# Routed experts: TensorE's tiles without a loop, and the last 48 rows of the inner width in two products

## What was changed

The TensorE program of the stage is written out for all 72 tiles, with constants in its waits; the register addresses of an expert's weights are computed ahead of the tile's first product. The other engines keep their loop. The 48 hidden columns 128 to 175 are written twice by VectorE, to columns 128 to 175 and 192 to 239 of the hidden tile, so that after the turn they lie on partitions 0 to 47 and 64 to 111. Of the second copy VectorE then makes the residue in place. The weights come from the host in two copies as well; in `dws` partitions 0 to 63 hold the residue of the weights and 64 to 127 their rounded part. One product over 128 partitions gives both cross terms, one over 48 the main term. Silu writes a tile of its own, `sl`.

```diff
@@ -853,10 +853,11 @@
         xg = m.sb("xg", [P, RX, D])
         xh, xl = (big[n][:, :, :].rearrange("p k (n d) -> p (k n) d", d=D) for n in ("xh", "xl"))
         hid = m.sb("hid", [P, R4, 2 * P])
-        hh, hl = m.sb("hh", [P, R4, 2 * P], F32R), m.sb("hl", [P, R4, 2 * P], F32R)
+        sl = m.sb("sl", [P, 2, IM])
+        hh, hl = m.sb("hh", [P, R4, 2 * P], F32R), m.sb("hl", [P, R4, P], F32R)
         yb = m.sb("yb", [P, R4, D])
-        draw = m.sb("draw", [IMR, E * D])
-        dwh, dwl = m.sb("dwh", [IMR, E * D], F32R), m.sb("dwl", [IMR, E * D], F32R)
+        draw = m.sb("draw", [P, E * D])
+        dwh, dws = m.sb("dwh", [P, E * D], F32R), m.sb("dws", [P, E * D], F32R)
         stage = m.sb("stage", [P, PIECES, P1W])
         own = m.sb("own", [P, 2 * NG * SUB, E])
         start = m.sb("start", [P, 2 * NG * SUB])
@@ -913,74 +914,67 @@
 
             @block.tensor
             def _(pe):
-                def turn_x(n, j):
-
-                    pe.wait_ge(x_in[j % RX], 16 * (n // UNROLL + 1) if isinstance(n, int) else j_turn(n, j))
-                    reach_then(pe, x_lo, n - 1, pe_passed)
+                def turn_x(n):
+
+                    pe.wait_ge(x_in[n % RX], 16 * (n // RX + 1))
                     for k in range(KD):
-                        last = pe.transpose(px[j % 2][:, k * P:(k + 1) * P], xg[:, j % RX, k * P:(k + 1) * P], ident[:, :])
+                        last = pe.transpose(px[n % 2][:, k * P:(k + 1) * P], xg[:, n % RX, k * P:(k + 1) * P], ident[:, :])
                     last.then_inc(x_turned, 1)
 
-                def j_turn(n, j):
-                    return (turn_of[0] + j // UNROLL + 1) * 16
-
-                def gate_up(n, j, expert):
+                def gate_up(n, weights):
                     pe.wait_ge(x_lo, n + 1)
-                    reach(pe, hu_done, n - 1)
                     for k in range(KD):
-                        last = mm3(pe, pg[j % 2][:, 0:2 * IM],
-                                   (xh[:, j % R4, k * P:(k + 1) * P], xl[:, j % R4, k * P:(k + 1) * P]),
-                                   tuple(a[:, bass.ds(expert * BLKM + k * 2 * IM, 2 * IM)] for a in (mh, ml)),
-                                   k == 0, k == KD - 1)
+                        last = mm3(pe, pg[n % 2][:, 0:2 * IM],
+                                   (xh[:, n % R4, k * P:(k + 1) * P], xl[:, n % R4, k * P:(k + 1) * P]),
+                                   weights[k], k == 0, k == KD - 1)
                     last.then_inc(gu_done, 1)
 
-                def turn_hidden(n, j):
+                def turn_hidden(n):
                     pe.wait_ge(hu_done, n + 1)
-                    reach_then(pe, h_lo, n - 1, pe_passed)
                     for k in range(2):
-                        last = pe.transpose(ph[j % 2][:, k * P:(k + 1) * P], hid[:, j % R4, k * P:(k + 1) * P], ident[:, :])
+                        last = pe.transpose(ph[n % 2][:, k * P:(k + 1) * P], hid[:, n % R4, k * P:(k + 1) * P], ident[:, :])
                     last.then_inc(h_turned, 1)
 
-                def down(n, j, expert):
+                def down(n, weights):
                     pe.wait_ge(h_lo, n + 1)
-                    reach(pe, y_taken, n - 1)
-                    out, s = py[j % 2][:, 0:D], j % R4
-                    mm3(pe, out, (hh[:, s, 0:P], hl[:, s, 0:P]),
-                        tuple(a[:, bass.ds(expert * BLKM + KD * 2 * IM, D)] for a in (mh, ml)), True, False)
-                    mm3(pe, out, (hh[0:IMR, s, P:2 * P], hl[0:IMR, s, P:2 * P]),
-                        tuple(a[:, bass.ds(expert * D, D)] for a in (dwh, dwl)), False, True).then_inc(y_done, 1)
-
-                turn_of = [0]
-
-                def body(i, first, last):
-                    turn_of[0] = i
-                    def word(turn):
-                        return nc.tensor.value_load(big["turn_experts"][0:1, bass.ds(turn, 1)],
-                                                    min_val=0, max_val=E ** UNROLL - 1)
-
-
-                    def expert(j):
-                        return words[int(j < 0)] // E ** (j % UNROLL) % E
-
-                    words = [word(i), None]
-                    for j, n in steps(i, first, last):
-                        if runs(j, 0, first, last):
-                            gate_up(n, j, expert(j))
-                        if runs(j, -2, first, last):
-                            turn_x(n + 2, j + 2)
-                        if runs(j, 2, first, last):
-                            if first and j == 2:
-                                pe.wait_ge(down_lo, 1)
-                            if not first and j == 0:
-                                words[1] = word(i - 1)
-                            down(n - 2, j - 2, expert(j - 2))
-                        if runs(j, 1, first, last):
-                            turn_hidden(n - 1, j - 1)
-
-                turn_x(0, 0)
-                turn_x(1, 1)
+                    out, s = py[n % 2][:, 0:D], n % R4
+                    mm3(pe, out, (hh[:, s, 0:P], hl[:, s, 0:P]), weights[0], True, False)
+                    pe.matmul(out, hh[:, s, P:2 * P], weights[1][1], start=False, stop=False, skip_group_check=True)
+                    pe.matmul(out, hh[0:IMR, s, P:2 * P], weights[1][0], start=False, stop=True,
+                              skip_group_check=True).then_inc(y_done, 1)
+
+                def word(turn):
+                    return nc.tensor.value_load(big["turn_experts"][0:1, turn:turn + 1], min_val=0, max_val=E ** UNROLL - 1)
+
+                def of_expert(e):
+
+                    at, rest = e * BLKM, e * D
+                    up = [tuple(a[:, bass.ds(at + k * 2 * IM, 2 * IM)] for a in (mh, ml)) for k in range(KD)]
+                    low = [tuple(a[:, bass.ds(at + KD * 2 * IM, D)] for a in (mh, ml)),
+                           (dwh[0:IMR, bass.ds(rest, D)], dws[:, bass.ds(rest, D)])]
+                    for both in up + low:
+                        for a in both:
+                            pe.lower_ap(a)
+                    return up, low
+
+                turn_x(0)
+                turn_x(1)
                 pe.wait_ge(hid_zero, 1)
-                over_turns(pe, body)
+                chosen = {}
+                for n in range(NT + 2):
+                    if n < NT:
+                        if n % UNROLL == 0:
+                            experts = word(n // UNROLL)
+                        chosen[n] = of_expert(experts // E ** (n % UNROLL) % E)
+                        gate_up(n, chosen[n][0])
+                    if n + 2 < NT:
+                        turn_x(n + 2)
+                    if n >= 2:
+                        if n == 2:
+                            pe.wait_ge(down_lo, 1)
+                        down(n - 2, chosen[n - 2][1])
+                    if 1 <= n <= NT:
+                        turn_hidden(n - 1)
 
             @block.scalar
             def _(act):
@@ -991,8 +985,8 @@
 
                 def silu(n, j):
                     act.wait_ge(gu_done, n + 1)
-                    reach(act, h_turned, n - R4 + 1)
-                    nc.scalar.activation(hid[:, j % R4, 0:IM], pg[j % 2][:, 0:IM], ACT.Silu).then_inc(s_done, 1)
+                    reach(act, hu_done, n - 1)
+                    nc.scalar.activation(sl[:, j % 2, :], pg[j % 2][:, 0:IM], ACT.Silu).then_inc(s_done, 1)
 
                 def split_hidden(n, j):
                     act.wait_ge(h_turned, n + 1)
@@ -1025,12 +1019,17 @@
 
                 def hidden(n, j):
                     dve.wait_ge(s_done, n + 1)
-                    V.tensor_tensor(hid[:, j % R4, 0:IM], hid[:, j % R4, 0:IM], pg[j % 2][:, IM:2 * IM],
+                    reach(dve, h_turned, n - R4 + 1)
+                    V.tensor_tensor(hid[:, j % R4, P + HALF:P + HALF + IMR], sl[:, j % 2, P:IM], pg[j % 2][:, IM + P:2 * IM],
+                                    ALU.mult)
+                    V.tensor_tensor(hid[:, j % R4, 0:IM], sl[:, j % 2, :], pg[j % 2][:, IM:2 * IM],
                                     ALU.mult).then_inc(hu_done, 1)
 
                 def split_hidden(n, j):
                     dve.wait_ge(h_hi, n + 1)
-                    V.tensor_tensor(hl[:, j % R4, :], ph[j % 2][:, 0:2 * P], hh[:, j % R4, :], ALU.subtract).then_inc(h_lo, 1)
+                    V.tensor_tensor(hl[:, j % R4, :], ph[j % 2][:, 0:P], hh[:, j % R4, 0:P], ALU.subtract)
+                    low = hh[HALF:P, j % R4, P:2 * P]
+                    V.tensor_tensor(low, ph[j % 2][HALF:P, P:2 * P], low, ALU.subtract).then_inc(h_lo, 1)
 
                 def take_y(n, j, i):
                     dve.wait_ge(y_done, n + 1)
@@ -1063,7 +1062,8 @@
                 dve.wait_ge(placed, 3)
                 V.tensor_tensor(big["place"][:, :], start[:, :], flat["rank"], ALU.add).then_inc(placed, 1)
                 dve.wait_ge(down_hi, 1)
-                V.tensor_tensor(dwl[:, :], draw[:, :], dwh[:, :], ALU.subtract).then_inc(down_lo, 1)
```

(10 more changed lines are left out.)

## What the kernel has to compute

```python
x = x + _L0_ffn_ref(_L0_cond_ref(x, ...), ...)
...
def _L0_ffn_ref(x, Wr, Wg, Wu, Wd):      # H = 256, I = 176, E = 8, K = 2
    ...
    g = jnp.einsum('bsh,ehi->besi', x, Wg)
    u = jnp.einsum('bsh,ehi->besi', x, Wu)
    h = jax.nn.silu(g) * u
    y = jnp.einsum('besi,eih->besh', h, Wd)
    return jnp.einsum('bse,besh->bsh', combine, y)
```

## The kernel as it stood

| what | us |
|---|---|
| median of 3 runs (1305.4 to 1311.0) | 1305.9 |
| the profiled execution's own time | 1309.1 |
| its span | 1307.3 |
| the stage of routed experts, first to last product, about | 520 to 717 |
| granted TensorE clock, 540 to 710 us, share of full speed | 1.00 |
| TensorE busy in 560 to 680 us, per 20 us | 19.2 |
| weights of the last 48 rows: load issued, first read | 510.67, 515.46 |
| VectorE, one subtraction of 128x256 / product of 128x176 | 0.42 / 0.34 |

### Profiler output for the unedited kernel

How to read it: one execution, slowest core, us unless ns; L and a number is a source line. 1 busy time by engine, 2 the same in 40 slices (tenths; PEclk the granted TensorE clock), 3 DMA queues, 4 the chain that set the end, 5 groups by cost and what they waited for, 6 DMA issues and landing times. The chain is left out here.

```text
span 1307.3 us, 19305 instructions
## 1 busy us (share of the span) xinstructions
PE 1196.3 (92%) x5842; PEld 956.0 (73%) x5843; DVE 705.8 (54%) x1533; ACT 442.4 (34%) x871; POOL 437.6 (33%) x454
## 2 busy tenths in 40 slices
PE   6999999999999973999999158999999999999997
PEld 5787878787787862878787136787878787878776
DVE  4436353443636346555555125767676767665653
ACT  4332323223232321333333124434343535343421
POOL 0213222232313222655552313434334343332222
PEclk9999999999999995999999578999999999999999
DMA  5010000001010002443442302020202020200010
GB/s 200 1 46 30 21 29 25 25 25 37 13 45 13 26 1 64 118 125 115 123 116 81 103 16 65 17 81 17 81 17 82 14 84 19 83 25 33 1 33 17
DMA packets 52147, 67.47 MB, mean 52 GB/s; under 512 B 5819, under 2 KB 44497, under 8 KB 52049
## 3 DMA queue, kind: packets, MB, share of 16 engines
q1 hardware_dynamic: 45569, 49.00, 11.8%
q0 software_dynamic: 6528, 17.83, 4.8%
HBM read 44.79 MB, written 22.02 MB: 51 GB/s over the span
## 5 line engine op out<-in xcount | busy, mean ns | idle before, releaser
L825 POOL TENSOR_TENSOR p_hl<-p_s,p_hh 128x512 fp32r<-128x512 f32 x64 | 84.1, 1315 | 351.4 <-ACT p_hh L583 351.4
L674 DVE TENSOR_TENSOR p_s<-p_s,p_pair 128x512 f32<-128x512 f32 x64 | 44.0, 687 | 151.3 <-ACT p_s L578 150.2
L1831 POOL TENSOR_TENSOR p_cl<-p_s,p_ch 128x512 fp32r<-128x512 f32 (+1 forms) x48 | 69.0, 1438 | 169.0 <-ACT p_ch L1545 169.0
L578 ACT ACTIVATE p_s<-p_pair 128x512 f32<-128x512 f32 x64 | 38.3, 598 | 233.7 <-PE p_pair L108 233.7
L1691 DVE TENSOR_TENSOR p_s<-p_s,p_pair 128x512 f32<-128x512 f32 (+1 forms) x96 | 65.2, 684 | 93.6 <-ACT p_s L1540 90.4
L1831 POOL TENSOR_TENSOR p_ml<-p_mx,p_mh 128x512 fp32r<-128x512 f32 (+1 forms) x48 | 66.5, 1387 | 111.7 <-ACT p_mh L1550 111.7
L106 PE MATMUL p_pair<-w_xl,w_wh 128*128 128x512 f32 x256 | 102.5, 400 | 0.0
L107 PE MATMUL p_pair<-w_xh,w_wl 128*128 128x512 f32 x256 | 101.6, 397 | 0.0
L108 PE MATMUL p_pair<-w_xh,w_wh 128*128 128x512 f32 x256 | 101.6, 397 | 0.0
L1540 ACT ACTIVATE p_s<-p_pair 128x512 f32<-128x512 f32 (+1 forms) x96 | 57.2, 596 | 107.1 <-PE p_pair L108 106.6
L1852 POOL DMA_INDIRECT w_xraw<-y,p_places x64 | 66.1, 1033 | 79.6 <-DVE p_xc L1646 66.3
(11 more groups left out here) (322 smaller groups left out, 3234.4 us busy)
## 6 DMA issues: line engine op xcount, KB each, us to landing
y<-p_yb SPq DMA_DIRECT2D x72, 128.0 KB, 1.7
p_stage<-w SPq DMA_DIRECT2D x36, 121.5 KB, 2.4
w_xraw<-xT SPq DMA_DIRECT2D x8, 512.0 KB, 3.6
h<-p_rows SPq DMA_DIRECT2D x8, 512.0 KB, 3.2
p_xc<-x SPq DMA_DIRECT2D x8, 512.0 KB, 4.5
x<-p_xc SPq DMA_DIRECT2D x8, 512.0 KB, 3.0
p_yo<-x SPq DMA_DIRECT2D x8, 512.0 KB, 3.9
out<-p_yo SPq DMA_DIRECT2D x8, 512.0 KB, 3.0
```

The source lines that it names most:

```text
L578: nc.scalar.activation(s[:, c % 2, :], pair[c % 2][0][:, :], ACT.Silu).then_inc(s_done, 1)
L674: nc.vector.tensor_tensor(s[:, c % 2, :], s[:, c % 2, :], pair[c % 2][1][:, :], ALU.mult).then_inc(h_done, 1)
L825: nc.gpsimd.tensor_tensor(hl[:, c % RING, :], s[:, c % 2, :], hh[:, c % RING, :], ALU.subtract).then_inc(h_lo, 1)
L1831: nc.gpsimd.tensor_tensor(out, a, b, ALU.subtract).then_inc(sem, 1)
```

## Measured

Run time stayed within half a per cent, down by 0.25%.

| what | before | after |
|---|---|---|
| median of 20 runs each, us | 1308.57 | 1305.42 |
| ratio, 95% interval | | 0.9975 (0.9963 to 0.9987) |
| the profiled execution's own time / span, us | 1309.1 / 1307.3 | 1305.4 / 1303.6 |
| first gate product of the routed experts | 520.21 | 521.24 |
| last down product | 718.90 | 709.93 |

The kernel became 3.1 us faster, a quarter of the forecast. The stage with the change gained more than that: the last stage begins 8.8 us earlier. The last stage itself, whose code is unchanged, then took 5.1 us longer.

What follows compares the result with a forecast made beforehand. The prediction took TensorE, busy almost without a break, to bound the routed experts, with a tile's chain barely binding after the change. Joins 6 plus tiles 12 minus start 5 gave 13 us less: 1293 us, between 1279 and 1303 us.

Steps and rivals of the forecast that it cites:

- What bounds the stage: Routed experts: TensorE is busy almost without a break, waiting for no engine; a tile's chain has 0.15 us in hand.
- The joins of the loop: Eight joins of TensorE's loop in the routed experts, 0.85 us a turn, mostly lost without the loop: about 6 us.
- The tile: Each of 72 routed-expert tiles falls by 0.1 to 0.3 us: 7 to 22 us in all, 12 likeliest.
- The start: Ahead of the first routed-expert tile: 2.7 times the weight bytes and one more VectorE pass, priced at 5 us.
- The strongest way to slower: Written-out instruction stream stalls 0.85 us every second tile: 31 us, ending at 1324 us; slower by over 0.5% had 0.09.

## Review

### Why the prediction was wrong

The forecast was 1293 us, 13 us less; measured were 3.1 us less. The main cause is that the way of the hidden rows over ScalarE and VectorE already set the length of a tile, and VectorE's second residue operation lengthened this way by 0.17 us. So the product taken from TensorE brought almost nothing, and the tile went from 2.53 to 2.52 us only. The change's two halves work against each other. TensorE's tiles written out, with three products as before, took the kernel from 1309.3 to 1292.0 us. The two products for the last 48 rows, put on top, brought it back to 1304.0 us in the same series (1305.4 us in the 20 runs of the change itself). By the traces 5.6 us of that lie in the longer stage, about 4 us in a stop of VectorE in the last stage, some 2 us in the later start of the stage and 1.4 us at the end of the kernel; that is about 13 us against the 12 us of the medians.

Step by step:

- **What bounds the stage.** The prediction said that TensorE waits for no other engine, and that the way from the turned hidden rows over ScalarE and VectorE back to the down product has 0.15 us in hand. This is the step that failed. The 0.15 us were the time from the residue's end to the start of the product that it releases. In the stage's tail, where TensorE has nothing else to do, the product starts exactly as late behind the turn (1.45 us) and the tile is exactly as long (2.53 us). TensorE's next turn waits in order behind this product, so the way was a closed loop as long as the tile, and had nothing in hand.
- **The joins of the loop, 6 us forecast.** Right in kind, too small: about 1.4 us each instead of the 0.85 us read from TensorE's listed waits. From the first turn of hidden rows to the last it was 191.2 us before, 11.6 us more than 71 tiles of 2.53 us; after, 181.3 us, 2.4 us more than 71 tiles of 2.52 us. The joins gave some 9 us.
- **The tile, 12 us forecast.** The forecast's own terms gave less: 0.12 us for the product, less the 0.03 us by which the longer way was to exceed its 0.15 us, are 6.5 us in 72 tiles; the rest of the 12 us had no row behind it. The third product did go, and the down products' time fell by 0.09 us where 0.12 us were forecast. VectorE's residue became two operations of 0.29 us in place of one of 0.42 us, as forecast. But with no slack the second counted in full: the tile went from 2.53 to 2.52 us, about 1 us in all. When the down product is moved one tile later, so that the way has slack, the same instructions take 2.35 us a tile and the kernel 1287.8 us; with three products there the tile is 2.47 us. The product was worth its 0.12 us, but only where the way isn't the limit. With TensorE's tiles written out, three products kept and no such slack, the tile is 2.46 us, as long as with it: there TensorE's own products are as much the limit.
- **The start, 5 us forecast.** 1.0 us in the two traces, 2.0 us as the mean of five traces with the second pass against three without. The pass of VectorE took 1.23 us. The 2.7 times larger load of the weights landed as fast as before: its first reader started 4.8 us behind the issue in both traces.
- **The last stage, not forecast.** It took 5.1 us longer: 4.3 us more in one group and 1.4 us more at the end of the kernel, where TensorE's granted clock was 0.54 instead of 0.74 over 6 us for a cause that is not shown, less some 0.6 us elsewhere. VectorE's program, counted as built, grew by 69 instructions ahead of its last loop, and its first operation behind that loop started after 3.1 to 3.3 us of nothing instead of 0.7 us. The stop came in all three traces with the loop 69 or 70 instructions further on, and in none of the five at 0, 1, 129 or 256. With 60 idle instructions put ahead of the loop the kernel took 1300.0 us instead of 1305.4 us (20 runs) or 1304.0 us (7 runs). In each of the three stops the DMA queue of instructions moved one packet, of 8 KB, about 1.2 us behind the stop's start; in the five traces without a stop it moved none between the same two operations. The queue doesn't say for which engine the packet came. The Trainium skill, in "Runtime: NRT & Kernel Launch", section "Instruction fetch mechanics", says that each engine streams its instructions in blocks of 256, and that a taken branch to a place outside the two blocks at hand stalls for a fetch. A stop that comes and goes with the place alone, with a packet of instructions in it, agrees with that; that a branch is taken there is not shown. The size of a block stays open: the shifts without a stop, 0, 1, 129 and 256, lie within one instruction of a multiple of 128, so these runs can't tell blocks of 128 from blocks of 256, and no other places but 69 and 70 were tried.
- **The strongest way to slower** named a written-out stream of TensorE that stalls on its supply. TensorE's stream didn't: 0.2 us of such waits in 120 us. A stop without a listed wait came on VectorE instead, which was left in its loop.

In sum: 9 us for the joins and 1 us for the tile, less 1 us for the start, are the 8.8 us by which the last stage began earlier; its 5.1 us leave 3.7 us in the two profiled executions, against 3.1 us in the medians.

### What to carry to other kernels

A short gap between a producer's end and its consumer's start need not be slack: look for a stretch where the consumer's engine has nothing else to do, and if the gap and the period are the same there, the loop of dependences is the limit, and as long as it is, work taken from the busy engine is worth nothing. Then a cheaper change can be to give the way one more tile of room: here the down product moved one tile later brought the changed kernel 16 us with no instruction removed. And when unchanged code after the change becomes slower, compare the distances of its repeating marks group by group; a stop at a loop's end can come from nothing but the length of the program ahead of it.

### What the runs showed of the hardware that was not expected

- A product over 48 rows took TensorE longer than one over 128 rows, with the same 256 columns, when its neighbours used 128 rows. Behind a product over 128 rows it starts 0.21 us later instead of 0.12 us. As the only one of its kind it takes 0.31 us to the next instruction (601.96 to 602.27); with two more 48-row products behind it, the first took 0.22 us, the second 0.12 us and the last 0.20 us to the turn.
- With TensorE's tiles written out (constants in the waits, fewer waits and addresses made ahead) the time from VectorE's end to TensorE's start fell from 0.15 to 0.06 us in the stage's tail.
- A stop of VectorE of 3.1 to 3.3 us behind a loop, with one packet of instructions moved in it, came and went with the number of instructions ahead of the loop.
- Waits that are already met are not free on VectorE: 374 of them, two to an instruction, held it 18.9 us, 0.05 us each.
